# A graph-attention kernel: the edge stage works in pairs of units, and a bucket's sum stays in PSUM

## The edit

Units are taken two at a time: 4 x 128 edges for each VectorE instruction, with four pairs' buffers in rotation instead of eight units'. The sum of a bucket is kept in one of two PSUM banks, chosen by the lowest bit of the bucket's number; it is copied to `aggr` after each unit but never read back, and before each unit a bf16 matmul of zeros clears the other bank. The reciprocal of the softmax sum scales a copy of the one-hot on ScalarE, so VectorE multiplies the values by the bare exponentials from SBUF. The query tiles, once one load of 90 tiles after a load of 8, come in pieces of 7 tiles (one of 21). The gather buffers are cleared by VectorE in four pieces, and TensorE sums one pair behind. The diff, cut to its core:

```diff
-LAG = 3
-QLAG = 2
+RP = DEPTH // 2
+QLAG = 1
 NG = 7
 NGROUPS = BUCKETS // NG
+
+QC = 7
+QCHUNKS = BUCKETS // QC
+QAHEAD = 4
...
+            of_unit = unit_table[:].rearrange("o (u a) -> o u a", a=2)
             HU = UNITS // 2
             dve.wait_ge(s["units_found"], 1)
             for k, of in enumerate((kv_ps, tq_ps)):
-                dve.tensor_scalar(unit_bucket[:, k * HU:(k + 1) * HU], of[0:1, 0:HU], float(BUCKETS - 1), None, ALU.min)
-                dve.tensor_scalar(lagged_bucket[:, LAG + k * HU:LAG + (k + 1) * HU], of[0:1, 0:HU], float(BUCKETS - 1), None, ALU.min)
-            dve.memset(lagged_bucket[:, 0:LAG], 0)
-            dve.memset(unit_bucket[:, UNITS:], 0)
-            dve.memset(lagged_bucket[:, LAG + UNITS:], 0).then_inc(s["unit_ready"], 1)
...
+        rec = sb("urec", [P, RP, 4, REC])
+        dst_i = sb("udst", [P, RP, 4], I32)
+        kvx = sb("ukvx", [P, RP, 4, TAB])
         iota_bf = sb("uiota_bf", [P, P], BF16)
-        ohb = sb("uonehot_bf", [P, DEPTH, 2, P], BF16)
         ident_bf = sb("uident_bf", [P, P], BF16)
-        oh = sb("uonehot", [P, DEPTH, 2, P])
-        ohc = sb("uonehot_cut", [P, DEPTH, 2, P])
-        ohT = sb("uonehotT", [P, 2, 2, P])
-        sc = sb("uscores", [P, 2, 2, NH])
-        mx = sb("umax", [P, 2, 2])
-        ex = sb("uexp", [P, 2, 2, NH])
-        sm = sb("usum", [P, 2, 2])
-        rc = sb("urecip", [P, 2, 2])
-        turn_ps = [ps(f"turn_ps{k}", [P, 4, P], BF16) for k in range(2)]
-        q_ps = [ps(f"uq_ps{k}", [P, 2, H]) for k in range(2)]
-        attn_ps = [ps(f"attn_ps{k}", [P, 512]) for k in range(2)]
-        ag_ps = [ps(f"ag_ps{k}", [P, 512]) for k in range(2)]
+        zeros_bf = sb("uzeros_bf", [P, H], BF16)
+        ohb = sb("uonehot_bf", [P, RP, 4, P], BF16)
+        ohc = sb("uonehot_cut", [P, RP, 4, P])
+        oh = sb("uonehot_share", [P, 2, 4, P])
+        ohT = sb("uonehotT", [P, 2, 4, P])
+        sc = sb("uscores", [P, 2, 4, NH])
+        mx = sb("umax", [P, 2, 4])
+        ex = sb("uexp", [P, 2, 4, NH])
+        sm = sb("usum", [P, 2, 4])
+        rc = sb("urecip", [P, 2, 4])
+        turn_ps = [ps(f"turn_ps{k}", [P, 8, P], BF16) for k in range(2)]
+        q_ps = [ps(f"uq_ps{k}", [P, 4, H]) for k in range(2)]
+        ag_ps = ps("ag_ps", [P, 2, 512])
...
+        GATHER_AHEAD, SELECT_AHEAD, TURN_AHEAD, QUERY_AHEAD, SUM_BEHIND, KEEP_BEHIND = 3, 3, 2, 1, 1, 2
...
+            sp.dma_start(aggr[:, QLAG:QLAG + QC, :], q_v[:, 0:QC, :]).then_inc(q_in, 16)
+
+            def ask(i, k):
+                if k == 0:
+                    sp.wait_ge(q_in, i * 16 + 32)
+                    sp.dma_start(aggr[:, bass.ds(i * QC + (QLAG + QAHEAD * QC), QC), :], q_v[:, bass.ds(i * QC + QAHEAD * QC, QC), :]).then_inc(q_in, 16)
...
+                for j in range(4):
...
-            pool.memset(kvx[:], 0.0).then_inc(s["blank"], 1)
-            pool.wait_ge(s["blank"], 1)
...
+            def cut_off(v, k, i, first, half):
+                if half == 0:
+                    act.wait_ge(rec_in[k], i * 16 + 16)
+                    act.wait_ge(s["onehot_ready"], v + 1)
+                    if not first:
+                        act.wait_ge(s["ag_done"], v - (RP - 1))
+                for j in range(2 * half, 2 * half + 2):
                     m = act.activation(ohc[:, k, j, :], ohb[:, k, j, :], ACT.Copy, scale=rec[:, k, j, R_CUT:R_CUT + 1])
-                m.then_inc(s["cut_ready"], 1)
-
-            def exponent(u, k, i, first):
+                if half == 1:
+                    m.then_inc(s["cut_ready"], 1)
+
+            def share(v, k, i, first):
+                act.wait_ge(s["recip_done"], v + 1)
+                if not (first and k < 2):
+                    act.wait_ge(s["ag_done"], v - 1)
+                for j in range(4):
+                    m = act.activation(oh[:, k % 2, j, :], ohb[:, k, j, :], ACT.Copy, scale=rc[:, k % 2, j:j + 1])
+                m.then_inc(s["share_ready"], 1)
...
-            def keep(u, k, b):
-                if isinstance(u, int) and u == 0:
-                    act.wait_ge(s["zeroed"], 1)
-                else:
-                    act.wait_ge(s["ag_added"], u)
-                act.activation(aggr[:, bass.ds(b + 1, 1), :].rearrange("p a f -> p (a f)"), zrow[:], ACT.Copy)
-                act.wait_ge(s["ag_done"], u + 1)
-                act.activation(aggr[:, bass.ds(b, 1), :].rearrange("p a f -> p (a f)"), ag_ps[k % 2][:, 0:H], ACT.Copy).then_inc(s["ag_added"], 1)
+            def copy_sum(b, side):
+                return act.activation(aggr[:, bass.ds(b, 1), :].rearrange("p a f -> p (a f)"),
+                                      ag_ps[:, bass.ds(side, 1), 0:H].rearrange("p a f -> p (a f)"), ACT.Copy)
+
+            def keep_first(v, buckets, sides):
+                act.wait_ge(s["ag_done"], v + 1)
+                if not (isinstance(v, int) and v == 0):
+                    act.wait_ge(s["ag_added"], v)
+                copy_sum(buckets[0], sides[0]).then_inc(s["half_added"], 1)
+
+            def keep_second(v, buckets, sides):
+                act.wait_ge(s["half_added"], v + 1)
+                copy_sum(buckets[1], sides[1]).then_inc(s["ag_added"], 1)
...
+                if at >= 0:
+                    keep_first(v - KEEP_BEHIND, of[0][at:at + 2], of[1][at:at + 2])
+                cut_off(v, k, i, first, 0)
+                if at >= 0:
+                    keep_second(v - KEEP_BEHIND, of[0][at:at + 2], of[1][at:at + 2])
+                cut_off(v, k, i, first, 1)
+                behind(share, 1, v, k, i, first)
+                ahead(evacuate, TURN_AHEAD, v, k, i, first, last)
+                ahead(destinations, GATHER_AHEAD, v, k, i, first, last)
+                exponent(v, k, i, first)
...
+            def query(v, k, buckets, first, kept):
+                pe.wait_ge(s["ohT_ready"], v + 1)
                 if not (first and k < 2):
-                    pe.wait_ge(s["qk_done"], u - 1)
-                for j in range(2):
-                    m = pe.matmul(q_ps[k % 2][:, j, :], ohT[:, k % 2, j, :], aggr[:, bass.ds(b + QLAG, 1), :].rearrange("p a f -> p (a f)"), start=(j == 0), stop=True, skip_group_check=True)
+                    pe.wait_ge(s["qk_done"], v - 1)
+                for j in range(4):
+                    if j == 3 and kept is not None:
+                        pe.wait_ge(s["ag_added"], kept)
+                        pe.sem_inc(s["ag_waited"], 1)
+                    m = pe.matmul(q_ps[k % 2][:, j, :], ohT[:, k % 2, j, :], aggr[:, bass.ds(buckets[j // 2] + QLAG, 1), :].rearrange("p a f -> p (a f)"),
...
-                pe.matmul(ag_ps[k % 2][:, 0:H], ident[:], aggr[:, bass.ds(b, 1), :].rearrange("p a f -> p (a f)"), start=False, stop=True).then_inc(s["ag_done"], 1)
...
+            def aggregate(v, k, before, sides):
+                to = [ag_ps[:, bass.ds(side, 1), 0:H].rearrange("p a f -> p (a f)") for side in sides]
+                for a, other in enumerate((before, sides[0])):
+                    pe.matmul(ag_ps[:, bass.ds(1 - other, 1), 0:H].rearrange("p a f -> p (a f)"), zeros_bf[:, 0:P], zeros_bf[:], start=True, stop=True, skip_group_check=True)
+                    if a == 0:
+                        pe.wait_ge(s["cut_ready"], v + 1)
+                        pe.wait_ge(s["phys_done"], v + 1)
+                    for j in range(2):
+                        pe.matmul(to[a], ohc[:, k, 2 * a + j, :], kvx[:, k, 2 * a + j, 2 * H:3 * H], start=False, stop=False, skip_group_check=True)
+                pe.wait_ge(s["share_ready"], v + 1)
+                pe.wait_ge(s["av_done"], v + 1)
+                for a in range(2):
+                    for j in range(2):
+                        m = pe.matmul(to[a], oh[:, k % 2, 2 * a + j, :], kvx[:, k, 2 * a + j, H:2 * H], start=False, stop=(j == 1), skip_group_check=True)
+                m.then_inc(s["ag_done"], 1)
...
+                    near[:] = load_table(mybir.EngineType.PE, 2 if first else i * (4 * RP) + 2, 2 * RP + 5)
...
-            def normalise(u, k, i, first):
-                q = k % 2
-                dve.wait_ge(s["recip_done"], u + 1)
-                if not (first and k < 2):
-                    dve.wait_ge(s["av_done"], u - 1)
-                dve.tensor_tensor(attn_ps[q][:, 0:2 * NH].rearrange("p (j h) -> p j h", j=2), ex[:, q],
-                                  rc[:, q].unsqueeze(2).to_broadcast([P, 2, NH]), ALU.mult).then_inc(s["attn_ready"], 1)
...
+            def attend(v, k, i, first):
+                v_rows = kvx[:, k, :, H:2 * H].rearrange("p j (h d) -> p j h d", h=NH)
+                dve.tensor_tensor(v_rows, v_rows, ex[:, k % 2].unsqueeze(3).to_broadcast([P, 4, NH, HD]), ALU.mult).then_inc(s["av_done"], 1)
...
+            for k in range(RP):
+                dve.memset(kvx[:, k], 0.0).then_inc(s["blank"], 1)
...
+            def pair(v, k, i, first, last):
+                query_key(v, k, i, first)
+                behind(invert, 1, v, k, i, first)
+                score(v, k, i, first)
```

(206 more changed lines are left out.)

112 lines of the change are left out of this document (32 added, 80 removed).

## What the kernel has to compute

```python
w_phys = (silu(rbf @ w1 + b1) @ w2 + b2) * cutoff[:, None]
msg_phys = xn[col] * w_phys
q_e, k_e, v_e = (Q[row], K[col], V[col])
scores = sum(q_e * k_e, axis=-1) / sqrt(HD) * cutoff[:, None]
attn = softmax(scores, axis=1)                      # over the 8 heads
combined = msg_phys + gate * (attn[..., None] * v_e).reshape(-1, H)
aggr = segment_sum(combined, row, num_segments=n)
return x + aggr @ wo + bo                           # and the outer x + ...
```

## The kernel as it stood

| | |
|---|---|
| time, median of 3 | 6269.82 us |
| the profiled execution: its own time, and its span | 6296.27 us, 6294.5 us |
| busy in the span: PE, PEld, DVE, ACT, POOL | 5656.3, 4356.0, 4703.0, 3228.3, 3776.9 us |
| first gather of the edge stage | 3049.70 us |
| units in the edge stage (executions of L1072) | 928 |
| the same, in the window from 4000 to 5000 us | 301 |
| in that window: mean of one L1072, one L1028, one L917 | 690, 383, 1043 ns |
| 6200 to 6295 us: gathers left | 0 |

### Its profile

How to read it: one execution, slowest core, us unless ns; L and a number is a source line. 1 busy time by engine, 2 the same in 40 slices (tenths; PEclk the granted TensorE clock), 3 DMA queues, 4 the chain that set the end, 5 groups by cost and what they waited for, 6 DMA issues and landing times. The chain is left out here.

```text
span 6294.5 us, 114647 instructions
## 1 busy us (share of the span) xinstructions
PE 5656.3 (90%) x25995; PEld 4356.0 (69%) x25996; DVE 4703.0 (75%) x12728; ACT 3228.3 (51%) x12136; POOL 3776.9 (60%) x3580
## 2 busy tenths in 40 slices
PE   4578989888898898898599999999999999999999
PEld 3355656565565665565488888888888888888888
DVE  8587866556554444322599999999999999999995
ACT  4122323222232323222377777777777777777774
POOL 2466766666666666656566666666666666666661
PEclk9799999999999999999799999999999999999999
DMA  8433444334334433333799889989889899999935
GB/s 302 143 107 112 135 139 148 101 136 141 107 131 140 144 111 135 134 124 103 251 310 304 304 302 301 313 302 304 303 301 301 296 302 304 304 302 306 301 108 170
DMA packets 488022, 1350.31 MB, mean 215 GB/s; under 512 B 89470, under 2 KB 167078, under 8 KB 484714
## 3 DMA queue, kind: packets, MB, share of 16 engines
q0 software_dynamic: 230240, 900.22, 42.2%
q1 hardware_dynamic: 206760, 371.04, 18.3%
q10 hardware_dynamic: 50850, 77.03, 3.5%
HBM read 1074.68 MB, written 350.21 MB: 226 GB/s over the span
## 5 line engine op out<-in xcount | busy, mean ns | idle before, releaser
L917 POOL DMA_INDIRECT ukvx<-kvx_table,udst x1856 | 1940.6, 1046 | 1173.5 <-issue 529.6
L321 POOL DMA_INDIRECT records<-rows,slot_i x1660 | 1751.1, 1055 | 1107.6 <-DVE rows L570 501.0
L648 PE MATMUL w_ps<-w2s,hid 128*128 128x256 f32 x6656 | 1625.4, 399 | 218.9 <-DVE rows L570 188.9
L648 PEld LDWEIGHTS w_ps<-w2s,hid 128*128 128x128 f32 x6656 | 1284.8, 199 | 584.3 <-DVE rows L570 223.4
L754 ACT ACTIVATE hid<-hid_ps,b1t 128x512 f32<-128x512 f32 x832 | 525.7, 683 | 1853.6 <-PE hid_ps L637 979.6
L570 DVE TENSOR_TENSOR rows<-w_ps,b2b 128x512 f32<-128x512 f32 x832 | 569.1, 686 | 1171.9 <-PE w_ps L648 528.9
L1011 PE MATMUL uq_ps<-aggr,uonehotT 128*128 (+1 forms) x3712 | 1015.6, 396 | 83.2 <-issue 69.2
L1020 PE MATMUL ag_ps<-ukvx,uonehot_cut 128*128 128x256 f32 x3712 | 954.8, 380 | 0.0
L1023 PE MATMUL ag_ps<-ukvx,uonehot 128*128 128x256 f32 x3712 | 953.9, 379 | 0.0
L1023 PEld LDWEIGHTS ag_ps<-ukvx,uonehot 128*128 128x128 f32 x3712 | 706.5, 190 | 96.5
L1020 PEld LDWEIGHTS ag_ps<-ukvx,uonehot_cut 128*128 128x128 f32 x3712 | 706.5, 190 | 96.4
(11 more groups left out here) (166 smaller groups left out, 6165.2 us busy)
## 6 DMA issues: line engine op xcount, KB each, us to landing
urec<-records SPq DMA_DIRECT2D x928, 260.0 KB
rbf_in<-in_edge_attr SPq DMA_DIRECT2D x207, 256.0 KB
kvx_table<-kvx ACTq DMA_DIRECT2D x10, 3456.0 KB
ukvx<-kvx_table,udst POOLq DMA_INDIRECT x1856
records<-rows,slot_i POOLq DMA_INDIRECT x1661
records<-kvx SPq DMA_DIRECT2D x1, 25480.0 KB
fbase<-x_plus_h SPq DMA_DIRECT2D x14, 896.0 KB, 7.1
out<-fout SPq DMA_DIRECT2D x13, 896.0 KB, 4.9
```

What stands on the lines that cost most here:

```text
L321: pool.indirect_dma_start(recs, bass.IndirectOffsetOnAxis(ap=slot_i[:, q, t:t + 1], axis=0), rows[:, q, t, :], None).then_inc(scattered[q] ...
L648: m = pe.matmul(w_ps[j % 2][:, h, :], hid[:, k % 2, c, h, j * P:(j + 1) * P], w2s[:, c, :], start=(h == 0 and c == 0), stop=(c == 1), skip ...
L917: pool.indirect_dma_start(kvx[:, k, j, :], None, table, bass.IndirectOffsetOnAxis(ap=dst_i[:, k, j:j + 1], axis=0), bounds_check=NPAD - 1, ...
```

## Expected

TensorE was taken as the bound, VectorE and DMA close behind. From 6270 us, 204 us (0.22 us a unit over 928 units) and 25 us at the start were taken off: 6041 us, range 5965 to 6150.

## Measured

Run time went up by 7.6%.

The kernel takes 6735.41 us, the median of 10 runs (6726.93 to 6751.87), against 6261.29 us before (10 runs, 6240.57 to 6285.87): ratio 1.0759, 95% interval 1.0739 to 1.078. It is 474 us slower; 6041 us, 5965 to 6150, was forecast. The profiled execution took 6719.21 us, its span is 6717.5 us.

What follows compares the result with a forecast made beforehand.

Steps and rivals of the forecast that it cites:

- 3.05 with the loop turns and a longer table load.: TensorE in the edge stage: 2.90 us a unit becomes 3.05 once loop turns and a longer table load are included.
- TensorE comes to 2.90 us a unit, without waits.: TensorE per unit: identity matmul (0.43 us) goes, zero matmul (0.11 to 0.14 us) comes, from 3.19 to some 2.90 us.
- VectorE falls from 3.14 to 2.8 us a unit.: VectorE: four 512-wide operations per unit become four per pair, small ones halve, normalisation goes: about 3.14 to 2.8 us.
- TensorE and DMA now meet, and I expect 3.10 us a unit.: Edge stage pace: DMA no lower than 3.0 us, TensorE 3.05; 3.10 us a unit expected, against 3.32, gaining 204 us.
- The strongest way to end slower: Chain of ScalarE's late sum copy, TensorE's last query matmul and gathers: 6.8 us a pair, 6350 us; slower given 0.05.
- About 25 us at the start, from query tiles in pieces.: Start: engines wait some 30 us behind the bulk query load; loading in pieces removes about 25 us.

## Looking back

### Why the prediction was wrong

The prediction said: faster by 229 us, to 6041 us. The kernel became 474 us slower, 6735 against 6261 us.

**The main cause is one instruction of TensorE's sequencer.** Once in each turn of four pairs it reads 26 words of the bucket table into registers, and the change begins this read 2 words past a multiple of 16. It took 6.16 us; begun on a multiple of 16, it takes 1.88 us for 28 words. The matmuls that were already issued cover about 2 us of it; then TensorE stands still for 4.4 us, and over the 3.5 us behind that its granted clock is 0.54 in the turn shown. With the read begun two words earlier (28 words), and nothing else changed, the kernel took 6203.7 us, 532 us less; with a read of 26 words that begins 2 words off put into the kernel before, it took 6974 us, while the same 26 words read from a multiple of 8 words left it at 6280 us. The loss is thus no part of what the change set out to do.

Step by step:

- *"3.05 with the loop turns and a longer table load."* This step put TensorE at 2.90 us a unit and added 0.15 us for loop turns and the longer read of the table. It is the step that failed. As 0.13 us a unit of loop turns and waits were there before, 0.02 us a unit was left for the longer read, 0.16 us a turn of eight units. What the old read took (0.85 us for 12 words) and where the new one begins do not enter the sum. The read is in no busy time, and before the change it was hidden; only the "issue" waits, idle time for which the profile shows no cause, point at it. Its bad beginning was worth 532 us over 116 turns, 4.6 us each.
- *TensorE comes to 2.90 us a unit, without waits.* Right in size: undisturbed pairs of units repeat after 5.88 us, 2.94 us a unit. The identity matmul is gone and the zero matmuls are cheap.
- *VectorE falls from 3.14 to 2.8 us a unit.* Its 1024-wide operations take 1.14 us from start to start, against twice 0.60 for half the width, as assumed. Between 4000 and 5000 us it was busy for 740 us over 131 pairs, 2.83 us a unit, and idle for 26%: it was not the bound.
- *"TensorE and DMA now meet, and I expect 3.10 us a unit."* Too low, even with the read begun on a multiple of 16: 6.53 us a pair is 3.27 a unit. And DMA is not what TensorE meets. Near the end of the edge stage the units are empty and the DMA share falls from about 0.9 to 0.30, yet this kernel still takes 6.45 us a pair there; the kernel before, at a share of 0.33, still takes 3.33 us a unit. So a DMA share of 0.90 was no sign that DMA bandwidth was close to setting the pace. What adds some 0.65 us to the 5.88 us of an undisturbed pair stays open.
- *The strongest way to end slower: TensorE waits for ScalarE's copies of the sums, 6.8 us a pair, 6350 us.* The wait exists: between 4000 and 5000 us about a third of the pairs inside a turn are 6.6 to 6.7 us apart instead of 5.9, and in two of those TensorE stands still for 0.71 and 0.77 us ahead of its last two query matmuls. But it did not make the result. One edit put the two copies back to back and TensorE's wait for them behind the query matmuls. It gained nothing where the 26 words were read as 14 and 12 (6406 against 6402 us), and nothing where the read began on a multiple of 16 (6223 against 6204 us). There TensorE still waited 40.6 us of 1000 for the copies, where it was 50.9 us: the wait was moved rather than removed, so its part in the 6.5 us a pair is not settled.
- *About 25 us at the start, from query tiles in pieces.* Right in direction, too large. The wait for a record behind the bulk load of query tiles, 32 us before, was 14.1 us at the longest in the changed kernel. With the read begun on a multiple of 16, VectorE came to the seventeenth unit 79.6 us after the first gather, 87.8 us before. GpSimd's 10.3 us of clearing is gone too, but the first gather then waits for VectorE's clearing or a record, and comes 12.6 us after the last scatter of records began instead of 16.3. Together that is some 12 us.

So of the 694 us between 6041 and 6735 us, 532 us are the read. The pace of 3.27 instead of 3.10 us a unit makes 0.17 x 928 = 158 us, nearly all of the rest. With the read begun on a multiple of 16 the change is worth 67 us (6204 against 6270 us, ratio 0.9894, interval 0.9856 to 0.9931).

### What to carry to other kernels

Register loads by an engine's sequencer are in no busy time, and a table put together differently (here: two words per entry, entered at an odd entry) can change their price by a factor of three. When a change touches what is read into registers, look up the old load by its line, count the words and note on which word it begins; start it on a multiple of eight words, counted from the table's start (multiples of 8 and 16 are what was measured here), even if that reads words that aren't used. When "issue" waits stand once per loop turn, suspect the loop's own bookkeeping before the data flow. And do not take a high DMA share for a limit that is near: look for a stretch where the transfers fall away and see whether the pace changes.

### What the runs showed of the hardware

The price of a register load follows the word it begins on, counted from the table's start. In these traces TensorE's loads begun on a multiple of 8 or 16 words took: 12 words 0.85 us, 26 words 2.11 us, 28 words 1.88 us. Begun 2 words past a multiple of 16: 6 words 1.47 us, 14 words 3.36 us, 26 words 6.16 us; 26 words begun 2 words ahead of a multiple of 8, in the table of the kernel before, took 6.16 us too. The 6 words are the last load of the changed kernel:

```profile
L910 PEldq TENSOR_LOAD <-unit_table x1: 1469/1469/1469, 6593.4 to 6593.4; - x1
```

The loads of the second kind cost some 240 ns a word. Those of the first kind fit four words at a time at 0.27 us and single words for what is left (6 x 0.27 + 2 x 0.24 = 2.10 us for 26, 7 x 0.27 = 1.89 us for 28), which would explain why 28 words are cheaper than 26. Groups of four are an inference from these sums, and a short load costs more than they say: 4 words from word 8, TensorE's first load of the stage, took 0.52 us. Beginnings of 4 or of 1 and 3 words off weren't tried.

The Trainium skill, "Runtime: NRT & Kernel Launch", section "Instruction fetch mechanics", gives about 200 ns a register, even in bulk, for register loads that it describes as coming from HBM; the tables here lie in SBUF. By these traces that is near the price of the loads begun 2 words off (240 ns), while the others cost 67 to 81 ns a word. The Trainium skill, "DMA: Bandwidth & Descriptors", section "Latency and other measured facts", puts the floor of such a load at some 600 ns. Here it lies slightly lower: ScalarE's loads of 8 words took 0.55 us, TensorE's load of 4 words 0.52 us.

A pause of TensorE of 4.3 us was followed by 3.5 us at a granted clock of 0.54; behind the pauses of 21 turns it was 0.50 to 0.64, and the mean from 4000 to 5000 us was 0.92. The same 26 words read in 2.1 us, a read that left no such pause in the kernel before, left the mean at 0.99.
